# Edge attention: TensorE adds the slots of all five groups, with new orders of work on three engines

**Profile.** One profiled execution on the slowest core, in us unless ns is written; L12 is line 12 of the kernel. 1 busy time (PEld: TensorE's weight loads), 2 busy tenths in 40 slices (PEclk: granted clock), 3 DMA queues, 4 the chain that ended last, 5 costly groups with the idle time before them and its releaser, 6 DMA issues. The chain is left out here.

```text
span 2738.6 us, 36694 instructions
## 1 busy us (share of the span) xinstructions
PE 2229.9 (81%) x7911; PEld 971.0 (35%) x7912; DVE 2229.5 (81%) x3858; ACT 1753.6 (64%) x6867; POOL 1347.2 (49%) x1140
## 2 busy tenths in 40 slices
PE   1688888898699985489989899898899989899850
PEld 0344444455455533133333333333333333333220
DVE  7799999414577812499999999999999999999966
ACT  6577777112111111688888888888888888888813
POOL 5000000404550001777777777777777777777403
PEclk8799999888899997577787877878877787877875
DMA  3000000304786440122222222222222222222113
GB/s 70 6 0 0 0 0 0 94 1 144 235 268 198 148 137 20 21 60 74 72 72 74 72 74 72 74 72 74 72 72 72 72 72 72 72 72 72 65 54 102
DMA packets 105813, 205.35 MB, mean 75 GB/s; under 512 B 35333, under 2 KB 63638, under 8 KB 99998
## 3 DMA queue, kind: packets, MB, share of 16 engines
q1 hardware_dynamic: 63854, 156.28, 16.2%
q0 software_dynamic: 41904, 48.40, 8.1%
HBM read 76.22 MB, written 128.39 MB: 75 GB/s over the span
## 5 line engine op out<-in xcount | busy, mean ns | idle before, releaser
L1793 POOL DMA_INDIRECT hs<-h_table,gix x880 | 1131.0, 1285 | 395.0 <-issue 246.1
L1886 ACT ACTIVATE e<-wps,hs 128x32 f32<-128x32 f32 x5632 | 1020.6, 446 | 175.3 <-PE wps L1817 141.4
L1817 PE MATMUL wps<-w_edge,ef 18*128 18x512 f32 x1760 | 628.1, 792 | 207.6 <-DVE e L1923 104.0
L1839 PE MATMUL slot_sums<-e,ident 128*128 128x512 f32 x1408 | 746.2, 679 | 9.4 <-DVE e L1988 7.0
L1839 PEld LDWEIGHTS slot_sums<-e,ident 128*128 128x128 f32 x1408 | 289.0, 216 | 487.2 <-issue 446.1
L1817 PEld LDWEIGHTS wps<-w_edge,ef 18*128 18x128 f32 x1760 | 175.9, 223 | 615.0 <-ACT e L1886 258.4
L525 ACT CAST edges<-acc 128x400 f32 x600 | 295.1, 492 | 101.5 <-PE acc L512 75.0
L508 PE MATMUL acc<-q_hot,lo_hot 128*128 128x400 bf16 x1200 | 307.3, 338 | 53.2 <-DVE q_hot L482 51.4
L550 POOL DMA_INDIRECT got<-in_edge_rows,start x64 | 64.9, 1014 | 544.5 <-POOLq L463 418.2
L1923 DVE TENSOR_TENSOR e<-wps,hs 128x2048 f32<-128x2048 f32 x132 | 301.7, 2286 | 23.0 <-PE wps L1817 21.9
L482 DVE TENSOR_SCALAR q_hot<-qcol,qT 128x400 bf16<-128x400 bf16 x1200 | 290.4, 316 | 1.0 <-PE acc L512 0.9
(11 more groups left out here) (372 smaller groups left out, 1938.8 us busy)
## 6 DMA issues: line engine op xcount, KB each, us to landing
rows_state<-states SPq DMA_DIRECT2D x44, 1280.0 KB, 4.5
rows_shift<-shifts SPq DMA_DIRECT2D x44, 640.0 KB, 3.0
got_order<-edges_order SPq DMA_DIRECT2D x56, 256.0 KB, 3.1
ef_order<-efT SPq DMA_DIRECT2D x56, 256.0 KB, 3.3
hs<-h_table,gix POOLq DMA_INDIRECT x880
ef<-ef_order SPq DMA_DIRECT2D x44, 320.0 KB, 3.0
edges_order<-got POOLq DMA_DIRECT2D x32, 256.0 KB
edges_order<-msg_parts POOLq DMA_DIRECT2D x24, 256.0 KB
```

The source lines that it names most:

```text
L1793: nc.gpsimd.indirect_dma_start(out=hs[u][:, s, :], out_offset=None, in_=d["h_table"], in_offset=bass.IndirectOffsetOnAxis(ap=gix[u][:, s:s ...
L1817: nc.tensor.matmul(wps[:, bank, :], ef[u][k:k + KM, g * P:(g + 1) * P], w[k:k + KM, :], start=True, stop=True).then_inc(a_mult, 1)
L1839: ins = nc.tensor.matmul(sums[:, g % 2, :], ident[:, :], e[u][:, g * SLOTS + c, :], start=(c == 0), stop=(c == SLOTS - 1))
L1886: ins = nc.scalar.mul(e[u][:, s, at], wps[:, bank, at], hs[u][:, s, f:f + 1])
```

**Timings so far.**

| | before |
|---|---|
| three runs, median (lowest, highest) | 2740.59 us (2738.73, 2745.64) |
| profiled execution, its own time | 2740.33 us |
| its span in the trace | 2738.6 us |
| busy: TensorE, VectorE, ScalarE, GpSimd | 81%, 81%, 64%, 49% |
| ScalarE table loads at L1886 | 21 |
| matmuls of the slot sums (L1839) | 1408, mean 679 ns |

**Task.**

```python
def _L3_gnn_ref(feat, efeat, W_msg, b_msg, W_attn, b_attn, src, dst):
    ...
    w_m = (efeat @ W_msg + b_msg).reshape(E, in_f, -1)
    w_a = (efeat @ W_attn + b_attn).reshape(E, in_f, -1)
    h_src = feat[src][:, :, None]
    e1 = w_m * h_src
    e2 = w_a * h_src
    seg_max = jax.ops.segment_max(e2, dst, num_segments=N)
    ex = jnp.exp(e2 - seg_max[dst])
    denom = jax.ops.segment_sum(ex, dst, num_segments=N)
    attn = ex / denom[dst]
    ft = jax.ops.segment_sum(e1 * attn, dst, num_segments=N)
    return ft.sum(axis=1)
edge_index = jnp.stack([src, dst])
...
x = x + _L0_gnn_ref(h, edge_index, L0_gnn_W1, L0_gnn_b1, L0_gnn_W2, L0_gnn_b2, L0_gnn_W3, L0_gnn_b3)
...
x = x + _L1_gnn_ref(h, edge_index, L1_gnn_pre_w1, L1_gnn_pre_b1, L1_gnn_pre_w2, L1_gnn_pre_b2, L1_gnn_conv_w, L1_gnn_conv_b, L1_gnn_post_w1, L1_gnn_post_b1, L1_gnn_post_w2, L1_gnn_post_b2)
...
x = x + _L2_gnn_ref(h, src, dst)
h = jnp.maximum(_layernorm(x, axis=-1), 0.0)
x = x + _L3_gnn_ref(h, edge_attr_16, L3_gnn_W_msg, L3_gnn_b_msg, L3_gnn_W_attn, L3_gnn_b_attn, src, dst)
```

**Modification.** TensorE adds the slots of group 4 as well (in the last block VectorE still does). Slot 12's product is made earlier, the additions stand elsewhere in TensorE's order, slots 4 and 5 and slots 6 and 7 are made one behind the other, ScalarE's exponentials of a block are spread between the multiplications of the next, and VectorE's subtractions, multiplications and accumulations are reordered. ScalarE takes one exponential of a column of ones before its loop.

```diff
--- before.py
+++ after.py
@@ -1683,12 +1683,12 @@
     EARLY, LATE1, LATE3 = (4, 5, 6), (7,), (12, 13, 14, 15)
     BYACT = [*EARLY, *LATE1, *LATE3]
 
-    ORDER = [4, 5, 0, 1, 2, 3, 6, 7, 8, 9, 10, 11, 12, 16, 17, 18, 19, 13, 14, 15]
+    ORDER = [4, 5, 0, 1, 2, 3, 6, 7, 12, 8, 9, 10, 11, 16, 17, 18, 19, 13, 14, 15]
     NV, NS = len(VOPS), len(BYACT)
     VBANKS = 4
-    BYPE = 4
-    SUM_READ = (3, 4, 6, 7)
-    SUM_DONE = (2, 2, 3, 4)
+    BYPE = BG
+    SUM_READ = (5, 4, 6, 7, 8)
+    SUM_DONE = (2, 2, 3, 4, 5)
     NM = 2
     assert BG == 5 and SLOTS == 4 and sorted(ORDER) == list(range(BLK))
     with ExitStack() as ctx:
@@ -1707,10 +1707,11 @@
         shifts = [sb(f"shifts{u}", [P, BG, CH]) for u in range(2)]
         scale = [sb(f"scale{u}", [P, CH]) for u in range(2)]
         pairs = sb("pairs", [P, BG, 2 * F, F])
+        begun = sb("begun", [P, 1])
         wps = ctx.enter_context(nc.psum_tensor("wps", [P, VBANKS + 2, 2 * CH], F32))
         sums = ctx.enter_context(nc.psum_tensor("slot_sums", [P, 2, 2 * CH], F32))
-        a_w, a_mult, a_read_v, a_read_s, a_sub, a_exp, a_weighed, a_sum, a_halved, a_acc, a_shift, a_last, a_step, a_go = (
-            sem("a_" + s) for s in "w mult read_v read_s sub exp weighed sum halved acc shift last step go".split())
+        a_w, a_mult, a_read_v, a_read_s, a_sub, a_exp, a_weighed, a_sum, a_acc, a_shift, a_last, a_step, a_go = (
+            sem("a_" + s) for s in "w mult read_v read_s sub exp weighed sum acc shift last step go".split())
         a_marks = sem("a_marks")
         a_gix = [sem("a_gix0"), sem("a_gix1")]
         a_ef = [sem("a_ef0"), sem("a_ef1")]
@@ -1848,16 +1849,15 @@
                             summed(u, before, g)
 
                     add(1)
-                    for_act(u, b, (4,))
+                    for_act(u, b, (4, 5))
                     add(0)
-                    for_act(u, b, (5,))
                     for_dve(u, b, 0, NV)
-                    for_act(u, b, (6,))
+                    for_act(u, b, (6, 7))
                     add(2)
-                    for_act(u, b, (7,))
-                    for_dve(u, b, 1, NV + 1)
                     add(3)
                     for_act(u, b, (12,))
+                    for_dve(u, b, 1, NV + 1)
+                    add(4)
                     for_dve(u, b, 2, NV + 2)
                     for_act(u, b, (13, 14, 15))
 
@@ -1870,9 +1870,10 @@
                     for u in range(2):
                         pe.wait_ge(a_ef[u], i * 16 + 32)
                         period(u, i * 2 + (2 + u), i * 2 + u)
-                for u in range(2):
-                    for g in (1, 0, *range(2, BYPE)):
-                        summed(u, BLOCKS - 2 + u, g)
+                for g in (1, 0, *range(2, BYPE)):
+                    summed(0, BLOCKS - 2, g)
+                for g in (1, 0, *range(2, 4)):
+                    summed(1, BLOCKS - 1, g)
 
             @block.scalar
             def _(act):
@@ -1886,16 +1887,20 @@
                             ins = nc.scalar.mul(e[u][:, s, at], wps[:, bank, at], hs[u][:, s, f:f + 1])
                         ins.then_inc(a_read_s, 1)
 
-                def exponentials(u, b):
+                def rescaled(u, b):
 
                     act.wait_ge(a_sub, b * (BG + 1) + 1)
                     nc.scalar.activation(scale[u][:, :], scale[u][:, :], ACT.Exp).then_inc(a_exp, 1)
-                    for n, g in enumerate(reversed(range(BG))):
-                        act.wait_ge(a_sub, b * (BG + 1) + (n + 2))
+
+                def exponentials(u, b, groups):
+
+                    for g in groups:
+                        act.wait_ge(a_sub, b * (BG + 1) + (BG + 1 - g))
                         e2 = all_e2(u, g, g + 1)[:, 0, :, :]
                         nc.scalar.activation(e2, e2, ACT.Exp).then_inc(a_exp, 1)
 
                 act.sem_inc(a_read_s, NS)
+                nc.scalar.activation(begun[:, :], keep["ones"][:, 0:1], ACT.Exp)
                 act.wait_ge(a_gather[0], GM)
                 multiply(0, 0, BYACT)
 
@@ -1903,16 +1908,21 @@
                     act.wait_ge(a_gather[1 - u], gathered)
                     act.wait_ge(a_sum, b * BYPE + 1)
                     multiply(1 - u, b + 1, EARLY)
-                    exponentials(u, b)
+                    rescaled(u, b)
+                    exponentials(u, b, (4, 3))
                     multiply(1 - u, b + 1, LATE1)
+                    exponentials(u, b, (2,))
                     act.wait_ge(a_sum, b * BYPE + 4)
-                    multiply(1 - u, b + 1, LATE3)
+                    multiply(1 - u, b + 1, LATE3[0:1])
+                    exponentials(u, b, (1, 0))
+                    multiply(1 - u, b + 1, LATE3[1:])
 
                 with act.Fori(0, BLOCKS // 2 - 1) as i:
                     turn(0, i * 2, i * GM + GM)
                     turn(1, i * 2 + 1, i * GM + 2 * GM)
                 turn(0, BLOCKS - 2, BLOCKS // 2 * GM)
-                exponentials(1, BLOCKS - 1)
+                rescaled(1, BLOCKS - 1)
+                exponentials(1, BLOCKS - 1, (4, 3, 2, 1, 0))
 
             @block.vector
             def _(dve):
@@ -1986,10 +1996,7 @@
                     for g in range(BG):
                         pair = e[u][:, g * SLOTS:(g + 1) * SLOTS, :].rearrange("p c (i a o) -> p (c i) a o", a=2, o=F)
                         ins = nc.vector.tensor_tensor(pair[:, :, 1, :], pair[:, :, 0, :], pair[:, :, 1, :], ALU.mult)
-                        if g < BYPE:
-                            ins.then_inc(a_weighed, 1)
-                        else:
-                            v.add(ins)
+                        ins.then_inc(a_weighed, 1)
 
                 def halve(u, g):
 
@@ -2010,9 +2017,9 @@
                         four(states[u][:, 0, :]), four(states[1 - u][:, BG - 1, :]),
                         bc(scale[u][:, :].rearrange("p (i o) -> p i o", o=F), 2, 2), ALU.mult))
 
-                def accumulate(v, u, b, g):
-
-                    if g < BYPE:
+                def accumulate(v, u, b, g, by_pe=BYPE):
+
+                    if g < by_pe:
                         total = sums[:, g % 2, :]
                         dve.wait_ge(a_sum, b * BYPE + (BYPE + SUM_DONE[g]))
                     else:
@@ -2029,7 +2036,6 @@
                 v = Steps(dve, a_step)
                 dve.sem_inc(a_acc, BG)
                 dve.sem_inc(a_sum, BYPE)
-                dve.sem_inc(a_halved, 1)
                 for u in range(2):
                     dve.sem_inc(a_stored[u], 16)
                     gather_index(u, u)
@@ -2071,9 +2077,7 @@
                     v.wait(found)
                     for g in range(2):
                         v.wait(up(v, u, g))
-                    shifted = up(v, u, 2)
-                    halve(w, 4).then_inc(a_halved, 1)
-                    v.wait(shifted)
+                    v.wait(up(v, u, 2))
                     shifted = up(v, u, 3)
                     carry(v, w, b - 1, i * 16 + 16 * u)
                     v.wait(shifted)
@@ -2092,13 +2096,13 @@
                             multiply(w, b + 1, n)
 
                     subtract(u, 4)
+                    subtract(u, 3)
                     next_block(0)
-                    for g in reversed(range(4)):
-                        subtract(u, g)
+                    subtract(u, 2)
+                    subtract(u, 1)
                     accumulate(v, w, b - 1, 2)
+                    subtract(u, 0)
                     next_block(1)
-                    dve.wait_ge(a_halved, b + 1)
-                    quarter(v, w, 4)
                     accumulate(v, w, b - 1, 3)
                     accumulate(v, w, b - 1, 4)
                     dve.wait_ge(a_acc, b * BG + BG)
@@ -2115,12 +2119,12 @@
                 weigh(v, 1, BLOCKS - 1)
                 carry(v, 1, BLOCKS - 1, 16 * (BLOCKS // 2))
                 v.wait(v.n)
-                for g in range(BYPE, BG):
+                for g in range(4, BG):
                     v.then(halve(1, g))
                     quarter(v, 1, g)
                 v.wait(v.n)
                 for g in range(BG):
-                    accumulate(v, 1, BLOCKS - 1, g)
+                    accumulate(v, 1, BLOCKS - 1, g, by_pe=4)
                 dve.wait_ge(a_acc, BLOCKS * BG + BG)
                 nc.vector.tensor_copy(lastrow[:, 0:2 * CH], states[1][:, BG - 1, :]).then_inc(a_last, 1)
                 nc.vector.tensor_copy(lastrow[:, 2 * CH:ROW], shifts[1][:, BG - 1, :]).then_inc(a_last, 1)
```

**Outcome.** Change in run time: +0.23%.

| | before | after |
|---|---|---|
| median of 25 runs (lowest, highest) | 2739.25 us (2736.6, 2745.64) | 2745.97 us (2742.22, 2749.72) |
| ratio, 95% interval | | 1.0023 (1.0016 to 1.0029) |
| span of the profiled execution | 2738.6 us | 2742.5 us |
| its own time | 2740.33 us | 2744.22 us |
| TensorE, VectorE busy | 2229.9, 2229.5 us | 2241.5, 2161.2 us |

What follows compares the result with a forecast made beforehand. VectorE was taken to set the pace, only just: busy 33.06 of 34.14 us a block. 2740.6 - 65 (1.55 us in each of 42 blocks) + 2 for the end = 2677 us, eight times in ten between 2635 and 2722 us.

Steps and rivals of the forecast that it cites:

- Taking the two vector operations away saves 1.9 us of work a block: In the attention loop, the fifth group's halving (1.22 us) and quartering (0.68 us) leave VectorE, 1.90 us a block.
- The mixture: Loop blocks between 31.8 us (full clock) and 33.3 us (clock falls): about 32.6 us, 1.55 us less, 65 us in all.
- The place of the falls: If the clock falls before the first addition, the block closes in about 33.3 us, saving 0.8 us, 35 us in all.
- The new orders: In the loop, ScalarE no longer waits 1.39 us for slot 5, made beside slot 4; its exponentials are spread between multiplications.
- The ends: The end of the kernel pays about 2 us for the extra additions of block 42.
- The rival I named: Clock falls earlier, stays at half through the second addition: 34.7 us a block, kernel 2765 us; chance of slower 0.04.
- The table load: ScalarE's table load leaves the attention loop; no separate size was given.

**Why the prediction was wrong.**

The forecast was 2677 us (2635 to 2722), 65 us saved; measured was 2745.97 us, 0.2% slower.

- **The main cause.** The changed kernel's block is closed by TensorE's chain, and TensorE's granted clock falls to 1.2 GHz in it: twice in the block read closely, and none of the 42 blocks of the steady loop had a mean clock above 0.90. VectorE was freed of 1.6 us of busy time a block (33.06 to 31.46) and waited for TensorE instead, 2.27 us a block where it had been 0.65; the block stayed at 34.14 us on the mean of 42 (before 34.16). With TensorE's long wait filled with idle matmuls and one addition moved, the clock stayed at full level, the block took 32.03 us and the kernel 2657.6 us, 3.1% below the old one. With the wait filled alone, blocks of the same instructions took 32.00 us without a fall and 33.70 us with one.
- **Taking the two vector operations away saves 1.9 us of work a block.** Nearly right: the busy time fell by 1.6 us, since the records of neighbouring operations overlap a little. At full clock the block was then VectorE's again, 31.41 of 32.03 us, against 31.8 us foretold.
- **The mixture, "about 32.6 us a block": this is the step that failed.** I took half of the blocks to run without a fall and priced a block with the one fall ahead of its first addition at 33.3 us. There was no mixture: no block had the full clock, and in the middle of the loop every block took between 33.74 and 34.47 us, 34.13 on the mean. The price alone was not far off. With only the addition of group 2 moved, which left that fall and took away a second one, blocks took 32.00 us where the first addition took 5.40 us and 33.5 us where it took 6.63; later in the same execution they took 34.13 us, at 6.71. A fall in the fifth addition, with the wait filled, cost 1.7 us. What I had put at nothing is the second fall in the block.
- **The place of the falls.** The forecast looked only ahead of the first addition, where ScalarE makes TensorE wait. That fall came (5.09 and 5.40 us for 3.70). The second, at 1627.7 us, I had not seen: it follows 3.35 us in which TensorE was busy for 3.03 us, but with products alone. It stretched two additions from 7.1 to 8.81 us and made VectorE wait up to 1.55 us for its second set of products.
- **The new orders.** I took them for a gain: ScalarE's wait of 1.39 us went, but its waits for products are now 1.95, 1.56 and 1.90 (or 2.55) us, 5.6 us a block for all it waits for TensorE against 4.3 before, and TensorE's wait for ScalarE ahead of slot 15 became one of 3.04 us. With the new orders and group 4 left on VectorE the kernel took 2775.4 us, 1.2% more than before. With group 4 on TensorE in the old orders it took 2742.4 us, no difference that can be told. Neither part gains alone, and the two together do not add up: 33 us and 2.5 us against 6.7 us.
- **The ends.** I gave 2 us for them. In the trace the first block lost 2.95 us to the new order, since VectorE's second set of products waits behind two of ScalarE's, and the tail 0.38 us; that is the visible part of the small loss. 1.32 us more lie ahead of the stage's first multiplication, and I have no cause for them.
- **The rival I named** (slower, 2765 us, with the clock at half through the second addition too) had the cause right and the place wrong: the second addition took 3.70 us.
- **The table load** left the loop. It had stood in a wait: blocks with it waited 2.31 us and loaded for 1.28, those without it waited 3.27, and the next wait evened out the 0.32 us between them (1.39 against 1.72 us). Taking it away alone was not tried.

What stays open: why the clock fell in a stretch in which TensorE was hardly idle, and what the change is worth if both kernels keep their clock. An estimate for the second is 61 us: with its waits filled, the old kernel took 33.49 us in its short blocks (in the one read, VectorE did not wait for TensorE), against 32.03 us in the changed kernel at full clock, over 42 blocks. That kernel's other blocks kept a fall that held VectorE up, and it took 2739.95 us, no less than without the filling.

**What to carry to other kernels.**

When work is moved to an engine that is busy for 90% of the block, count its chain at the clock that the trace shows, not at the best one, and look where the clock is lowered: the cost of a fall is real only where it meets work that others wait for. A move that frees the pacing engine is worth what the next chain leaves; here that was nothing at the granted clock (34.13 us a block against 34.14 before), while the same chain at full clock let a block end after 32.03 us. Fill a long wait with idle matmuls to find out what the clock takes: if the time falls although more is executed, that is the answer. If it does not fall, look where the remaining fall went before you call the clock harmless; in the old kernel it had only moved. An addition set between the small products took one of the two falls away with nothing added to the work, but the other stayed.

**What the runs showed of the hardware.**

- The granted clock fell in a stretch with little idling. In the 3.35 us before the fall at 1627.7 us TensorE was busy for 3.03 us, nearly all of it with matmuls that read 18 partitions. The fall at this place went with either of two edits: with one addition (128 partitions) moved into the stretch, and with the stretch left alone and the wait ahead of slot 15 filled (its products then ran in 2.44 us without a gap, and the two additions behind them took 7.13 us). The Trainium skill, "TensorE: Matmul & The Clock Gate", Part 1, says that the gate follows how busy the array has been. The two levels are seen here (the first addition of the kernel before took 5.85 us at a mean of 0.63, the second 3.70 us at 1.00), but busy time as this profile counts it did not foretell the fall.
- The time of a block gathered at one value. The middle 30 blocks took 34.14 us each on the mean in the old kernel, 34.13 in the changed one, 34.13 with group 4 on TensorE in the old orders and 34.12 in the old kernel with filled waits, at mean clocks of 0.81, 0.87, 0.90 and 0.95 and with 33.07, 31.48, 31.43 and 32.98 us of VectorE's time. It is no law: with the new orders and group 4 on VectorE it was 34.90 us, with the one wait filled 33.25, and where the clock never fell 32.03. It looks as if the falls and the blocks fall into step, so that a shorter block meets its fall at a dearer place. Two things speak for it. With group 4 on TensorE in the old orders the clock fell 0.57 us after the start of each of the two blocks read (from 1.00 to 0.50 at 1576.86 and again at 1611.0 us). And with one addition moved, a single execution ran blocks of 32.0, 33.4 and 33.5 us up to the 22nd and then 34.10 to 34.13 us up to the 40th. No run tests it by itself.
- More matmuls made the kernel faster: with the idle ones added it took 2709.5 us against 2746.0 us, and with one addition moved as well 2657.6 us (106 matmul records a block against 80).
